# Two buffers instead of four, and gathers one group ahead instead of two, in a graph layer's dense stage

### What does this kernel compute?

```python
def sage(h, Wl, b, Wr):
    agg = jax.ops.segment_sum(h[src], dst, num_segments=n) * inv_deg[:, None]
    return agg @ Wl.T + b + h @ Wr.T
h = jax.nn.relu(sage(x, W1l, b1, W1r))     # 256 -> 512
z = sage(h, W2l, b2, W2r)                  # 512 -> 256
x = _layernorm(x + z)
```

### What does the change do?

`x`, `slot` and `pq` and their semaphores get two buffers each instead of four. The load of `x` and the gather for group i now wait until the users of group i-2 (not i-4) are done with the buffer. SyncE's two loads become one step. GpSimd's steps are put in the order `add_x` (lag 1), `root` (lag 3), `gather` (lag 0), where it was `gather` (0), `add_x` (2), `root` (4). TensorE, ScalarE and VectorE keep their steps.

```diff
-        x = ring(4, "x", ROWS)
-        slot = ring(4, "slot", [P, J], I32)
-        pq = ring(4, "pq", [P, J, HID + D])
+        x = ring(2, "x", ROWS)
+        slot = ring(2, "slot", [P, J], I32)
+        pq = ring(2, "pq", [P, J, HID + D])
...
-            def load_slot(k, u):
-                sp.wait_ge(pq_in[u], landed(k, u, 1, J, ring=4))
+            def load(k, u):
+                sp.wait_ge(pq_in[u], landed(k, u, 1, J))
                 sp.dma_start(slot[u][:], rows(slot_v, k, u)).then_inc(slot_in[u], 16)
-
-            def load_x(k, u):
-                sp.wait_ge(xT_ps, upto(k, u, 4))
-                sp.wait_ge(xb_ok, upto(k, u, 4))
+                sp.wait_ge(xT_ps, upto(k, u, 2))
+                sp.wait_ge(xb_ok, upto(k, u, 2))
                 sp.dma_start(flat(x[u]), rows(x_v, k, u)).then_inc(x_in[u], 16)
 
-            pipelined(sp, NG, [(load_slot, 0), (load_x, 0)])
+            pipelined(sp, NG, [(load, 0)])
...
             def gather(k, u):
-                pool.wait_ge(slot_in[u], landed(k, u, ring=4))
-                pool.wait_ge(h_ps, upto(k, u, 4, KH))
-                pool.wait_ge(xb_ok, upto(k, u, 4))
+                pool.wait_ge(slot_in[u], landed(k, u))
+                pool.wait_ge(h_ps, upto(k, u, 2, KH))
+                pool.wait_ge(xb_ok, upto(k, u, 2))
...
             def add_x(k, u):
-                pool.wait_ge(pq_in[u], landed(k, u, 0, J, ring=4))
-                pool.wait_ge(x_in[u], landed(k, u, ring=4))
+                pool.wait_ge(pq_in[u], landed(k, u, 0, J))
+                pool.wait_ge(x_in[u], landed(k, u))
                 pool.wait_ge(summed, upto(k, u, 2, 2))
...
-            pipelined(pool, NG, [(gather, 0), (add_x, 2), (root, 4)])
+            pipelined(pool, NG, [(add_x, 1), (root, 3), (gather, 0)])
```

More of the change, by code:

```diff
@@ L746, in dense1 @@
         psZ = [ps("psZ0", J * D), ps("psZ1", J * D)] * (TURN // 2)
-        x_in, slot_in, pq_in, x1_out = S.ring("x_in", 4), S.ring("slot_in", 4), S.ring("pq_in", 4), S.two("x1_out")
+        x_in, slot_in, pq_in, x1_out = S.two("x_in"), S.two("slot_in"), S.two("pq_in"), S.two("x1_out")
         waited, xT_ps, xT_hi, xT_lo, h_ps, h_hi, h_lo = (sem(n) for n in (
@@ L810, in turn_x @@
             def turn_x(k, u):
-                pe.wait_ge(x_in[u], landed(k, u, ring=4))
+                pe.wait_ge(x_in[u], landed(k, u))
                 pe.wait_ge(xT_lo, upto(k, u, 1))
@@ L820, in stage @@
                 def stage(k, u):
-                    pe.wait_ge(pq_in[u], landed(k, u, 0, J, ring=4))
+                    pe.wait_ge(pq_in[u], landed(k, u, 0, J))
                     pe.wait_ge(xT_hi, upto(k, u))
```

### Where does the old version spend its time?

One profiled execution on the slowest core, in us unless ns is written; L12 is line 12 of the kernel. 1 busy time (PEld: TensorE's weight loads), 2 busy tenths in 40 slices (PEclk: granted clock), 3 DMA queues, 4 the chain that ended last, 5 costly groups with the idle time before them and its releaser, 6 DMA issues. The chain is left out here.

```text
span 3549.8 us, 69729 instructions
## 1 busy us (share of the span) xinstructions
PE 3135.3 (88%) x22651; PEld 2915.0 (82%) x22651; DVE 2247.0 (63%) x5287; ACT 1661.8 (47%) x2794; POOL 2005.2 (56%) x1972
## 2 busy tenths in 40 slices
PE   3666588887999999999999999788699999999997
PEld 2444488887999888988898889777699999999997
DVE  5666467765656555655565555466477777777776
ACT  0000133332433333433333333344388888888887
POOL 4556455553555555545555555344477777777774
PEclk7888899998999999999999999899899999999999
DMA  5877645555665556555655565255656666666653
GB/s 144 233 231 241 193 126 149 148 143 170 191 195 183 176 178 191 179 176 178 193 172 177 180 191 178 77 164 166 151 136 164 153 160 161 158 162 161 157 161 108
DMA packets 293646, 599.56 MB, mean 169 GB/s; under 512 B 89162, under 2 KB 167376, under 8 KB 293456
## 3 DMA queue, kind: packets, MB, share of 16 engines
q0 software_dynamic: 73696, 257.08, 29.0%
q10 hardware_dynamic: 94864, 192.70, 14.9%
q1 hardware_dynamic: 124896, 147.06, 14.2%
HBM read 403.50 MB, written 193.18 MB: 168 GB/s over the span
## 5 line engine op out<-in xcount | busy, mean ns | idle before, releaser
L860 ACT ACTIVATE d_hT_hi<-d_psH 128x512 fp32r<-128x512 f32 x392 | 234.7, 599 | 778.4 <-PE d_psH L146 778.4
L789 POOL DMA_INDIRECT d_pq<-pq_tab,d_slot x392 | 398.6, 1017 | 202.3 <-issue 164.7
L797 POOL TENSOR_TENSOR d_xb<-d_pq,d_x 128x1024 f32<-128x1024 f32 x98 | 234.2, 2390 | 474.5 <-DVE d_zs L900 474.5
L1169 POOL DMA_INDIRECT f_ag<-agg_tab,f_slot x392 | 398.9, 1018 | 168.5 <-issue 154.2
L889 DVE SCALAR_TENSOR_TENSOR d_hT_lo<-d_psH,d_hT_hi 128x512 fp32r<-128x512 f32 x392 | 269.9, 688 | 231.1 <-ACT d_hT_hi L860 230.1
L143 PE MATMUL d_psZ<-w2r_hi,d_hT_hi 128*128 128x256 f32 x1568 | 393.7, 283 | 0.0
L144 PE MATMUL d_psZ<-w2r_lo,d_hT_hi 128*128 128x256 f32 x1568 | 393.5, 283 | 0.0
L143 PE MATMUL d_psH<-d_xT_hi,w1r_hi 128*128 128x512 f32 x784 | 350.1, 447 | 0.0
L900 DVE TENSOR_TENSOR d_zs<-d_psZ,d_xb 128x512 f32<-128x512 f32 x196 | 135.5, 691 | 307.6 <-PE d_psZ L146 306.2
L144 PE MATMUL d_psH<-d_xT_lo,w1r_hi 128*128 128x512 f32 x784 | 314.9, 402 | 0.0
L144 PEld LDWEIGHTS d_psZ<-w2r_lo,d_hT_hi 128*128 128x128 f32 x1568 | 296.1, 189 | 8.2
(11 more groups left out here) (192 smaller groups left out, 9426.6 us busy)
## 6 DMA issues: line engine op xcount, KB each, us to landing
d_x<-in_x SPq DMA_DIRECT2D x98, 512.0 KB
x_tab<-d_x ACTq DMA_DIRECT2D x98, 512.0 KB, 5.7
f_x<-x_tab SPq DMA_DIRECT2D x98, 512.0 KB
out_rows<-f_o ACTq DMA_DIRECT2D x98, 512.0 KB, 3.4
p_tab<-e_p ACTq DMA_DIRECT2D x49, 512.0 KB
pq_tab<-e_p ACTq DMA_DIRECT2D x49, 512.0 KB
e_line<-in_dst_line SPq DMA_DIRECT2D x144, 128.5 KB
xs_tab<-e_xs ACTq DMA_DIRECT2D x49, 256.0 KB, 3.5
```

Source lines behind the costliest of these rows:

```text
L789: pool.indirect_dma_start(out=pq[u][:, j, :], out_offset=None, in_=pq_tab, in_offset=at(slot[u][:, j:j + 1]), bounds_check=bound, oob_is_e ...
L797: pool.tensor_tensor(xb[u][:], pq[u][:, :, HID:HID + D], x[u][:], ALU.add).then_inc(xb_ok, 1)
L860: act.activation(hT[0][u][:, m, :], psH[m % 2][:], ACT.Relu).then_inc(h_hi, 1)
L1169: pool.indirect_dma_start(out=ag[u][:, j, :], out_offset=None, in_=agg_tab, in_offset=at(slot[u][:, j:j + 1]), bounds_check=bound, oob_is_ ...
```

### What were the times without the change?

| what | value |
|---|---|
| time, median of 3 (lowest to highest) | 3560.08 us (3551.58 to 3560.40) |
| the profiled execution's time, and its span | 3551.58 us, 3549.8 us |
| TensorE busy over the span | 3135.3 us (88%) |
| VectorE, GpSimd, ScalarE busy | 63%, 56%, 47% |
| mean granted TensorE clock | 0.955 |
| matmuls of `dense1` that add gathered rows (L152, d_psH) start | 858.0 to 2268.3 us |
| `dense1`'s gathers (L789) start | 846.5 to 2227.4 us |

### Faster or slower?

The kernel now needs 3.8% more time.

| | time, median (lowest to highest) | span of the profiled execution |
|---|---|---|
| before | 3559.64 us (3551.58 to 3560.40, 4 runs) | 3549.8 us |
| after | 3689.01 us (3687.47 to 3699.57, 4 runs) | 3668.2 us |

The ratio is 1.0376, with a 95% interval of 1.0351 to 1.0399: 129 us slower. The mean granted clock is nearly the same (0.953, before 0.955; within `dense1` 0.98 both times), so that is no part of it. The profiled execution after (3669.97 us) was 19 us faster than the median of its kernel, so the traces show a little less of the loss than the medians.

A forecast was written before the change was run, and what follows sets the result against it. TensorE bounds the kernel before at 13.84 us a group; after, a 14.8 us GpSimd turn makes it wait. 86 groups x 1.05 us = 90 us takes 3560 us to 3650 us, 8 times in 10 between 3590 and 3735 us.

The forecast's parts named there:

- the ring: On GpSimd, `add_x` waits for the previous gather's landing and the next gather stands behind it: 14.8 us a turn against 13.84.
- the prediction's simple sum: GpSimd's turn: 4.69 us to first gather, 3.99 us to last, 6.1 us landing, together 14.8 us.
- 4.69 us to the first gather: On GpSimd, time from `add_x` to the group's first gather, 1444.10 to 1448.79 us in the profile before.
- 3.99 us to the last: On GpSimd, further time from a group's first gather to its last of four, read from the profile before.
- 6.1 us for a landing: Time from a gather's issue until it lands, read from the profile before.
- the last of four lands later than the median one: Among a group's four gathers, the last should land somewhat later than the median, adding 0.1 to 0.2 us.
- `root` in the ring: On GpSimd, the next gather stands behind `root` as well as `add_x`, within the 4.69 us to the first gather.
- The share that the loop's gap hides: The turn holding the loop's gap hides its share of the loss, leaving some 86 of 98 groups to pay.
- 86 x 1.05 = 90 us: Total loss: some 86 groups in which TensorE waits 1.05 us each, taking 3560 us to 3650 us.
- If landings counted from the end of the gather's instruction: Slower case for GpSimd's gathers: the instruction's 1.0 us adds on, a turn takes 15.8 us, time near 3730 us.
- If gathers landed near their minimum of 3.8 us: Strongest rival: fewer transfers in flight, turn 12.5 us, TensorE stays the bound, near 3560 us; within 0.3% had chance 0.09.
- The loads of `x` stayed early enough: Loads of `x` start after `add_x`, as before, and are needed over 10 us later.

### Why was the prediction right in its mechanism and short in its size?

**The direction and the cause were right.** The prediction said that the change closes a ring on GpSimd: `add_x` waits for the landing of the gather before it, the next gather is issued only behind that `add_x` and `root`, and TensorE waits for it. This is the main cause of the 129 us. With GpSimd's new order alone, on four buffers, the kernel took 3686.96 us (ratio 1.0393) against 3689.01 us (1.0376) for the whole change; with the two buffers kept and `add_x` waiting for a gather one turn older, it took 3513.76 us, less than the kernel before in the same comparison (3545.36 us, as for the order alone). So the order costs all of it and the halved buffers nothing. The trace after shows the ring itself: GpSimd idle before `add_x` until the gather's landing in 56 groups and for 335.0 us, and TensorE for 112.6 us (870 to 2380 us), where neither had such a wait between 870 and 2260 us before. In the other 40 groups VectorE's sum released `add_x` last, as before; the prediction's simple sum leaves that out.

**The step that was mis-sized is the landing.** The prediction built the ring from 4.69 us to the first gather, 3.99 us to the last and 6.1 us for a landing, and added 0.1 to 0.2 us because the last of four lands later than the median one. The first two terms were right (on average 4.6 and 4.05 us). The third, from the issue of the last gather to `add_x`, was 7.0 us on average in the turns that the landing set, where the prediction had 6.2 to 6.3 us. The 6.1 us were the median over all four gathers of a group, and a ring waits for the last: in the run with the order alone the first of a group landed after 4.2 us and the last after 6.4 us (medians of 50 groups), and after 6.7 us on average where it was what `add_x` waited for. So an ordinary turn took 15.65 us, 1.71 us more than before, where the prediction had 1.05 us.

**What makes the last gather late is the store of `x1`.** The last packet of a group's gathers ended 6.25 us after the fourth issue before and 6.14 us after. Before, that was hidden by gathers two groups ahead, and no wait in its trace shows it. With the store issued ahead of the gathers and not in the midst of them, one group later and with one relu stage split for it, but nothing else changed, it ended after 4.66 us, an ordinary turn took 14.57 us, and the kernel 3568.86 us: ratio 1.0078 and no longer 1.0376. So four fifths of the cost need both, the ring and the store inside it, as far as the new order of ScalarE has no gain of its own, which was not tried. With the loads of `x` nearly left out it still ended after 6.12 us, and the kernel took 3666.72 us: a load that is done before the gathers begin did not make them late. The Trainium skill, in "DMA: Bandwidth & Descriptors", section "Queues, rings and completion order", says that each DMA engine takes turns between the queues that have work for it, one packet each. The packet records agree that the two share the engines: while the store moved 94 to 104 KB in a microsecond, the gathers moved 156 to 220 KB, and 248 to 276 KB in the same microseconds of a turn with the store out of the way.

**`root` in the ring was counted rightly, but it cannot just leave it.** The prediction had `root` inside the 4.69 us. With `root` behind the gather the kernel took 3605.81 us, some 73 us less by the ratios, and the bound moved: ScalarE's norm waited for `root` (5.62 us in one turn), the turned `x` and a relu waited behind the norm, and TensorE waited 94.7 us for VectorE's low part. In that run the store came after the gathers as well, so its gain is not that of `root` alone.

**The share that the loop's gap hides was too small.** The prediction let the one turn in eight that holds the gap at the hardware loop's branch back cost nothing. These ten turns even became shorter, 17.17 us against 19.20 us, which gave 20 us back. 84 x 1.71 - 20 = 124 us, and 5 us more in the first three turns, where the prediction had 86 x 1.05 = 90 us; the two misses, in the ordinary turns and in those with the gap, partly cancel, and that is luck.

**The other ends did not come.** If landings counted from the end of the gather's instruction, the prediction had 3730 us; they count from its start, since in a turn of the run with the order alone `add_x` started 0.14 us behind the last gather's start plus its 6.9 us. If gathers landed near their minimum of 3.8 us with fewer in flight, it had no change; only the first of a group lands so soon, and the last took 5.1 us or more in each of the 47 groups recorded from the fourth on. The loads of `x` stayed early enough, as predicted: TensorE waited for none.

**Left open.** Why a turn with the loop's gap takes 19.2 us before, 17.2 us after and 16.1 us with two buffers and `add_x` one turn later was not tried; nor how the 73 us from moving `root` divide between its own time and the store's new place; nor what the store's new place is worth without the ring. The 40 groups whose `add_x` waited for VectorE's sum had turns just as long; the likely path, from the landing through TensorE to that sum, was not tested by itself.

### What carries over to other kernels?

When a step that waits for a transfer's landing is put ahead of the step that issues the next transfer on the same in-order engine, the two make a ring: add up issue, the landing of the last piece and the work between, and compare it with the time of a turn at the engine that sets the pace. Read the landing of the last piece, not the median of all, and look at which other transfers run in the same microseconds; a transfer that is slow but hidden before becomes the price once it lies on the ring. Fewer buffers cost nothing here as long as the step that waits for the landing stays one turn behind the issue.

### What did the runs show of the hardware that was not expected?

- Four gathers of 128 rows of 3 KB each, issued 1.3 us apart, landed 4.2, 5.5, 6.1 and 6.4 us after their own issue (medians of 50 groups, GpSimd's new order with four buffers): each takes longer than the one before.
- Their last packet ended 6.1 to 6.3 us after the fourth issue with a 512 KB store among them, and 4.6 to 4.8 us after it without.
- A 512 KB store issued some 2.7 us ahead of the first gather, not 3.3 us behind it (medians), with one relu stage split for it, was worth 3% of the whole kernel.
- Two buffers with the gathers issued right after TensorE frees one were 0.8% faster than four buffers (ratio 0.9916), all of it in the turns with the loop's gap.
